# Loading stage of a chunked GRU: zero matmuls ahead of the first x, the first unit in halves of k, the late x converted in halves and in another order

## The edit

Eight more zero matmuls run after the six that open the banks, and four more between the two halves of unit 0. Unit 0 makes all three products of the first half of k, and then those of the second. All units of Z take the product with w_lo ahead of the one with x_lo. The late x is converted in two halves of k instead of at once; ScalarE and VectorE convert the last quarter of Z's weights behind the emptying of units 0 and 1 instead of ahead of it, and VectorE converts the late x ahead of its small preparations and the opening seeds. The matmul that allows the seeds is now the last of the four between the halves. `x_split_of` gives the number of the conversion that a block k of a part needs.

```diff
--- before.py
+++ after.py
@@ -93,6 +93,7 @@
 SLOTS = 6
 BLOCK = KT * DIM
 
+WARM_BEFORE, WARM_BETWEEN = 8, 4
 W_ORDER = [Z, C, R, P_BLOCK, H_BLOCK + R, H_BLOCK + Z, H_BLOCK + C]
 ARRIVALS = [("w", Z), ("w", C), ("w", R), ("w", P_BLOCK), ("past", 0), ("w", H_BLOCK + R), ("w", H_BLOCK + Z), ("w", H_BLOCK + C),
             ("past", 1), ("past", 2), ("past", 3)]
@@ -291,6 +292,11 @@
 
         EARLY, LATE, ALL = slice(0, OWN_FOLD), slice(OWN_FOLD, OWN_LEN), slice(0, KT)
         X_PIECES = [(EARLY, slice(*HALVES[0])), (EARLY, slice(*HALVES[1])), (LATE, ALL)]
+        X_SPLITS = [(phases, slice(*ks)) for phases in (EARLY, LATE) for ks in HALVES]
+
+        def x_split_of(part, k):
+
+            return part * len(HALVES) + k // HALF + 1
 
         UNITS = [(g, part, m) for g, part in ((Z, 0), (Z, 1), (C, 0), (R, 1), (C, 1), (R, 0)) for m in range(KT)]
         STARTING = UNITS.index((R, 0, 0))
@@ -514,13 +520,14 @@
                 nc.scalar.activation(w_hi[:, Z, :, outs], staged(0)[:, :, outs], ACT.Copy, scale=W_SCALE).then_inc(w_hi_ready, 1)
 
             def split_x(i):
-                act.wait_ge(x_own_loaded[i], 16)
-                nc.scalar.activation(x_hi[:, X_PIECES[i][0], X_PIECES[i][1]], x_own[:, X_PIECES[i][0], X_PIECES[i][1]], ACT.Copy, scale=X_SCALE).then_inc(x_hi_ready, 1)
+                phases, ks = X_SPLITS[i]
+                act.wait_ge(x_own_loaded[min(i, OWN_PARTS)], 16)
+                nc.scalar.activation(x_hi[:, phases, ks], x_own[:, phases, ks], ACT.Copy, scale=X_SCALE).then_inc(x_hi_ready, 1)
 
             split_first(0)
             split_x(0)
             split_x(1)
-            for m in range(1, KT):
+            for m in range(1, KT - 1):
                 split_first(m)
             act.wait_ge(bias_ready, 1)
 
@@ -531,11 +538,13 @@
                 seed(1, g)
 
             keep(0)
+            split_first(KT - 1)
             split_x(2)
+            keep(2)
+            split_x(3)
             act.wait_ge(banks_opened, 1)
             seed_pass(0, 0)
             seed_pass(0, 1)
-            keep(2)
             split_w(C)
             keep(4)
             keep(6)
@@ -662,8 +671,8 @@
                 nc.vector.tensor_reduce(peaks[:, PEAKS - 1:PEAKS], h0_scaled[:], AX.X, ALU.max, apply_absolute_value=True).then_inc(peak_ready, 1)
 
             def split_x(i):
-                phases, ks = X_PIECES[i]
-                dve.wait_ge(x_own_loaded[i], 16)
+                phases, ks = X_SPLITS[i]
+                dve.wait_ge(x_own_loaded[min(i, OWN_PARTS)], 16)
                 dve.wait_ge(x_hi_ready, i + 1)
                 nc.vector.scalar_tensor_tensor(x_lo[:, phases, ks], x_own[:, phases, ks], X_SCALE, x_hi[:, phases, ks], ALU.mult, ALU.subtract).then_inc(x_lo_ready, 1)
 
@@ -801,16 +810,18 @@
             split_x(1)
             dve.wait_ge(small_loaded, 32)
             nc.vector.tensor_scalar(bias_seed[:], bias, SUM_SCALE, None, ALU.mult).then_inc(bias_ready, 1)
-            for m in range(1, KT):
+            for m in range(1, KT - 1):
                 split_first(m)
             dve.wait_ge(bias_ready, 1)
             keep(1)
+            split_first(KT - 1)
+            split_x(2)
+            split_x(3)
             prepare()
+            keep(3)
             dve.wait_ge(banks_opened, 1)
             past_seed_next(-1, Z)
             past_seed_next(-1, C)
-            split_x(2)
-            keep(3)
             split_w(C, 0)
             keep(5)
             split_w(C, 1)
@@ -1062,7 +1073,19 @@
                     last = nc.tensor.matmul(bank, zeros[:, 0:P], zeros[:], start=True, stop=True, skip_group_check=True)
                 return last
 
-            open_banks([bank[:, 0:KT * OWN] for bank in own_banks + past_banks]).then_inc(banks_opened, 1)
+            open_banks([bank[:, 0:KT * OWN] for bank in own_banks + past_banks])
+            open_banks([own_banks[R][:, 0:KT * OWN]] * WARM_BEFORE)
+
+            def x_products(u, weights, x, x_ready, ks, w_ready, first=False, final=False):
+
+                g, part, m = UNITS[u]
+                phases, outs = slice(part * OWN_FOLD, (part + 1) * OWN_FOLD), slice(m * P, (m + 1) * P)
+                for k in ks:
+                    pe.wait_ge(*w_ready(k))
+                    pe.wait_ge(x_ready, x_split_of(part, k))
+                    last = nc.tensor.matmul(x_banks[u % 2], weights[:, g, k, outs], x[:, phases, k, :],
+                                            start=first and k == 0, stop=final and k == KT - 1, skip_group_check=True)
+                return last
 
             def x_unit(u):
 
@@ -1070,17 +1093,24 @@
                 if u >= 2:
 
                     pe.wait_ge(x_kept[u % 2], u // 2)
-                phases, outs = slice(part * OWN_FOLD, (part + 1) * OWN_FOLD), slice(m * P, (m + 1) * P)
-                pe.wait_ge(w_hi_ready, m + 1 if g == Z else highs_to(g))
-                for k in range(KT):
-                    pe.wait_ge(x_hi_ready, len(X_PIECES) if part else k // HALF + 1)
-                    nc.tensor.matmul(x_banks[u % 2], w_hi[:, g, k, outs], x_hi[:, phases, k, :], start=k == 0, stop=False, skip_group_check=True)
-                for k in range(KT):
-                    pe.wait_ge(x_lo_ready, len(X_PIECES) if part else k // HALF + 1)
-                    nc.tensor.matmul(x_banks[u % 2], w_hi[:, g, k, outs], x_lo[:, phases, k, :], start=False, stop=False, skip_group_check=True)
-                for k in range(KT):
-                    pe.wait_ge(w_lo_ready, m + 1 if g == Z else lows_to(g) - (k < HALF))
-                    last = nc.tensor.matmul(x_banks[u % 2], w_lo[:, g, k, outs], x_hi[:, phases, k, :], start=False, stop=k == KT - 1, skip_group_check=True)
+                highs = lambda k: (w_hi_ready, m + 1 if g == Z else highs_to(g))
+                lows = lambda k: (w_lo_ready, m + 1 if g == Z else lows_to(g) - (k < HALF))
+                if u == 0:
+
+                    for half, ks in enumerate(HALVES):
+                        x_products(u, w_hi, x_hi, x_hi_ready, range(*ks), highs, first=True)
+                        x_products(u, w_lo, x_hi, x_hi_ready, range(*ks), lows)
+                        last = x_products(u, w_hi, x_lo, x_lo_ready, range(*ks), highs, final=True)
+                        if half == 0:
+                            open_banks([own_banks[R][:, 0:KT * OWN]] * WARM_BETWEEN).then_inc(banks_opened, 1)
+                elif g == Z:
+                    x_products(u, w_hi, x_hi, x_hi_ready, range(KT), highs, first=True)
+                    x_products(u, w_lo, x_hi, x_hi_ready, range(KT), lows)
+                    last = x_products(u, w_hi, x_lo, x_lo_ready, range(KT), highs, final=True)
+                else:
+                    x_products(u, w_hi, x_hi, x_hi_ready, range(KT), highs, first=True)
+                    x_products(u, w_hi, x_lo, x_lo_ready, range(KT), highs)
+                    last = x_products(u, w_lo, x_hi, x_hi_ready, range(KT), lows, final=True)
                 last.then_inc(x_summed, 1)
```

## The computation

```
comb = [x_t, h]
z = sigmoid(comb @ Wz + bz);  r = sigmoid(comb @ Wr + br)
h_cand = tanh([x_t, r*h] @ Wh + bh)
h_new = (1-z)*h + z*h_cand                 # the step's output
h_next = tanh(h_new @ Wp + bp) if (t+1) % 4 == 0 and t < T-1 else h_new
out = x + all h_new
```

## Where the time went without the edit

| what | value |
|---|---|
| time, median of 3 runs | 238.46 us (237.9 to 238.63) |
| time of the profiled execution | 238.85 us |
| its span on the slowest core (core 5) | 237.0 us |
| spans of all cores | 234.4 to 237.0 us |
| busy on core 5: TensorE, VectorE, ScalarE | 216.9 us (92%), 184.6 us (78%), 154.1 us (65%) |
| DMA, mean busy share from 12 to 30 us | 0.93 to 1.01 |

### Its profile

How to read it: one execution, slowest core, us unless ns; L and a number is a source line. 1 busy time by engine, 2 the same in 40 slices (tenths; PEclk the granted TensorE clock), 3 DMA queues, 4 the chain that set the end, 5 groups by cost and what they waited for, 6 DMA issues and landing times.

```text
span 237.0 us, 13084 instructions; the slowest of 8 cores (234.4 to 237.0 us)
## 1 busy us (share of the span) xinstructions
PE 216.9 (92%) x5852; PEld 205.3 (87%) x5852; DVE 184.6 (78%) x418; ACT 154.1 (65%) x385; POOL 32.3 (14%) x47
## 2 busy tenths in 40 slices
PE   2399979999989998999999999999999999889894
PEld 1178768889989998899899989999999999889893
DVE  0466569868997887889866876988878887888886
ACT  3465787567778886987865764775547656476641
POOL 0000000021222222243100000000013321133110
PEclk9999999999999999999999999999999999999999
DMA  5999999100000000000000000000000000200020
GB/s 97 225 279 337 329 325 317 75 4 3 3 3 6 3 6 4 4 6 3 6 3 6 4 3 6 3 6 3 7 3 4 6 3 6 93 6 3 3 73 22
DMA packets 5529, 13.57 MB, mean 57 GB/s; under 512 B 608, under 2 KB 3808, under 8 KB 4704
## 3 DMA queue, kind: packets, MB, share of 16 engines
q1 hardware_dynamic: 5184, 12.70, 17.4%
q10 hardware_dynamic: 288, 0.01, 0.1%
HBM read 11.66 MB, written 1.05 MB: 54 GB/s over the span
## 4 chain that ended last, share of the span: by engine, by line
PE 70%; DVE 9%; DMA 8%; ACT 4%; SPq 4%; issue 4%; DVEq 0%
PE own_bank L967 36%; PE past_bank L967 27%; DMA ring<-x_past_in 8%; PE spare L967 2%; SPq L373 2%; DVE peaks L682 2%; PE spare L1077 2%; PE spare L1083 2%; PE spare L1080 2%; DVE h_hi L720 1%; DVE taken L714 1%; ACT cand L448 1%; SPq L386 1%; SPq L375 1%; ACT w_store L437 1%
## 5 line engine op out<-in xcount | busy, mean ns | idle before, releaser
L967 PE MATMUL own_bank<-h_hi,w_store 128*128 128x65 f16 x1392 | 51.3, 193 | 4.1 <-DVE h_hi L751 1.6
L967 PEld LDWEIGHTS own_bank<-h_hi,w_store 128*128 128x128 f16 x1392 | 46.2, 97 | 5.5 <-issue 5.3
L967 PE MATMUL past_bank<-past_hi,w_store 128*128 128x64 f16 (+2 forms) x1008 | 46.2, 200 | 0.5 <-issue 0.4
L967 PEld LDWEIGHTS past_bank<-past_hi,w_store 128*128 128x128 f16 x1008 | 39.8, 98 | 0.8 <-issue 0.7
L491 ACT ACTIVATE own_bank<-x_sums 128x260 f32<-128x260 f32 x84 | 32.4, 392 | 4.4 <-DVE x_sums L643 2.4
L967 PE MATMUL past_bank<-past_h,w_store 128*128 128x64 f16 x912 | 34.3, 194 | 0.3
L967 PEld LDWEIGHTS past_bank<-past_h,w_store 128*128 128x128 f16 x912 | 30.3, 98 | 0.8 <-issue 0.4
L967 PE MATMUL own_bank<-rh_hi,w_store 128*128 128x65 f16 x688 | 25.4, 193 | 0.7 <-DVE rh_hi L698 0.5
L967 PEld LDWEIGHTS own_bank<-rh_hi,w_store 128*128 128x128 f16 x688 | 23.0, 97 | 1.4 <-issue 1.2
L448 ACT ACTIVATE cand<-own_bank 128x260 f32<-128x260 f32 x28 | 10.8, 385 | 18.0 <-PE own_bank L967 18.0
L411 POOL TENSOR_TENSOR past_zh<-past_z,past_h 128x256 f32<-128x256 f32 x13 | 8.8, 678 | 95.7 <-ACT past_z L459 95.7
(11 more groups left out here) (100 smaller groups left out, 376.9 us busy)
## 6 DMA issues: line engine op xcount, KB each, us to landing
ring<-w_in SPq DMA_DIRECT2D x6, 1024.0 KB, 14.5
ring<-x_past_in SPq DMA_DIRECT2D x4, 780.0 KB, 11.5
ring<-w_in SPq DMA_DIRECT2D x4, 256.0 KB, 8.1
x_own<-x_own_in SPq DMA_DIRECT2D x2, 272.0 KB, 7.6
x_own<-x_own_in SPq DMA_DIRECT2D x1, 544.0 KB, 7.9
out<-y SPq DMA_DIRECT2D x1, 512.0 KB, 3.3
out<-y SPq DMA_DIRECT2D x1, 384.0 KB, 3.4
out<-y SPq DMA_DIRECT2D x1, 128.0 KB, 1.7
```

The costliest lines, as they stand in the source:

```text
L967: return nc.tensor.matmul(dst, weights, v, start=False, stop=True, skip_group_check=True)
```

## On the chip

The kernel now needs 0.73% more time.

| | before | after |
|---|---|---|
| median time, runs side by side on one chip | 238.55 us (237.9 to 238.64) | 240.14 us (239.38 to 240.28) |
| the same comparison in a later session | 237.39 us | 238.83 us |
| profiled execution: its time, its span on the slowest core | 238.85, 237.0 us (core 5) | 239.38, 237.6 us (core 4) |
| instructions on that core | 13084 | 13375 |

The ratio of after to before is 1.0073, 95% interval 1.0052 to 1.0094; in the later session 1.0059 (1.0040 to 1.0079). The change makes the kernel slower by 1.4 to 1.6 us. All ratios here compare fast runs alone and aren't the quotients of the medians beside them, from which they differ by up to 0.14%; three runs of the later comparisons, at 256 to 258 us and a lower granted clock, are left out of them.

What follows compares the result with a forecast made beforehand. The slowest core was taken to be bound by the first past block's transfer and gain nothing; if its late landing was bad luck, other runs gain 0.5 us: 238.46 minus 0.5 was given as 237.9 us, between 236.7 and 239.1.

Steps and rivals of the forecast that it cites:

- A unit costs 1.39 us after the change as before: Units on TensorE at the higher clock level: 1.39 us each, unit 1 too instead of 2.48 us.
- TensorE gets to unit 2 some 2.0 us earlier: Start of unit 2: zero matmuls bring the higher clock level from about 9 us; TensorE some 2.0 us ahead.
- One term of the sum: End of unit 0: about 0.9 us earlier, with its second half of k arriving at about 10.8 us.
- The other, 1.09 us from a quicker unit 1: Unit 1 on TensorE: 1.39 instead of 2.48 us at the higher clock level.
- Of the lead, 0.5 us comes through on cores where no transfer limits: Where ScalarE's queue limits at the first past block, a third to a half of 1.4 us may be kept.
- The gate that it named there, the low half of C's weights: Units of C wait for it; its second piece starts at 22.24 us, takes 1.22 us; about 1.4 us of lead left.
- the first past block, the gate that the prediction had named: Ahead of unit 12: its transfer lands at 29.34 us on the slowest core, which gains nothing, 1.4 us more idle.
- The strongest way to slower: the clock falls in the longer idle time ahead of unit 12: Idle grows from 1.7 to about 3.1 us, TensorE's clock falls, next two units cost 2.2 us more: 240.6 us.
- The conversions in halves cost nothing: They add only one more instruction to ScalarE and VectorE each, in time that these spend waiting.

## Review

### Why the prediction was wrong

The main cause of the measured loss: the change doubles the semaphore waits ahead of the matmuls of the x units (a unit is 12 matmuls of 272 columns; 24 units make the products of x with the weights). A weight load carries one wait in this trace; the second becomes an instruction of its own in TensorE's queue, with a record of 51 ns. TensorE's queue has 515 such instructions instead of 251. They space the matmuls by 126 ns instead of 116, with a distance of 155 to 280 ns every eighth time, and 134 ns as the mean of units 6 to 13. The second waits put alone into the kernel before made it 1.0061 times as long (1.0042 to 1.0079); the change with them taken out took 0.9996 times the time before (0.9976 to 1.0016). The change as it was: 1.0073 and, again, 1.0059.

- **A unit costs 1.39 us after the change as before.** This failed, and it is the step that decided. The prediction took this price from the kernel before, and the only cost that it counted for the change was one more instruction on ScalarE and one on VectorE; the 264 added waits on TensorE it put at nothing, without a reason. By the traces the price of units 2 to 13 is 1.39 us with single waits, and with double ones 1.5 to 1.7 us (in two of the three traces with double waits, some cores kept 1.39 us in units 2 to 5). On one chip, over the mean of the cores, the changed kernel starts 0.83 us ahead at unit 2, level at unit 6, 0.95 us behind at unit 12 and 1.9 us behind at the first step of the recurrence behind unit 19; the time after that is nearly the same (192.3 and 192.0 us).
- **TensorE gets to unit 2 some 2.0 us earlier.** The mechanism was right: with single waits and the zero matmuls the x products ran 116 ns apart from the start of unit 1 on seven of eight cores, the higher level, and without the zeros unit 1 started at 227 ns on seven. The granted clock is 1.00 in the profile of both, so the level is read from the spacing: 272 columns in 226 ns is 1.2 GHz. The Trainium skill ("TensorE: Matmul & The Clock Gate", "Back-to-back issue gap") gives for the isolated gap of two matmuls columns over 1.2 GHz, and columns over 2.4 GHz plus 2.5 ns, an estimate of 227 and 116 ns here; the trace agrees with both, in a stream with a weight load ahead of each matmul. The size was off: 0.83 us as a mean of the cores. One term of the sum held: unit 1 started 0.93 us earlier, where 0.9 was expected. The other, 1.09 us from a quicker unit 1, gave nothing: from the start of unit 1 to that of unit 2 the kernel before needs 2.1 us as a mean of the cores of this chip, not the 2.48 of one core that the sum took, and the changed kernel 2.2 (1.4 to 2.8 by core and execution). Unit 2 waits there for the emptying of unit 0, behind the conversion of a quarter of Z's weights that had waited 1.47 us for its transfer on the core looked at. Taking only the zeros out of the kernel with single waits moved unit 2 by 0.2 us.
- **Of the lead, 0.5 us comes through on cores where no transfer limits.** (238.46 minus 0.5 is 238.0 us, not 237.9.) Nothing measurable came through: with single waits the ratio is 0.9996, and the forecast gain of 0.2% lies at the edge of its interval. Transfers stop the lead in two more places. First at unit 6, which waits for the emptying of unit 4; that stands in ScalarE's order behind the conversion of C's weights, which waits for their transfer (with single waits TensorE was idle there for 0.4 to 1.2 us on all cores). The prediction had not seen this gate, since in the kernel before the emptying ended 0.4 us, as a mean, ahead of TensorE's arrival. The gate that it named there, the low half of C's weights, which was to leave 1.4 us, never came into play: the lead at unit 8, the first of C, was 0.5 us at most as a mean of the cores, and unit 8 has no idle time ahead of it in any trace. With single waits and units 4 and 5 emptied ahead of that conversion, units 6 and 8 started 0.5 us earlier than in the kernel before on the same chip, and unit 12 started 0.2 us later: the lead was gone at the first past block, the gate that the prediction had named, where seven of eight cores waited 0.4 to 2.6 us, and the time was 1.0021 of the one before (0.9997 to 1.0046). The zeros, halves and order buy time ahead of a stage whose end is set by when data arrive, and the change makes none of these data arrive earlier.
- **The strongest way to slower: the clock falls in the longer idle time ahead of unit 12.** Slower it was, but not in this way. The second waits leave no idle time there. Where the idle time did grow, in that kernel with single waits and units 4 and 5 emptied first, it was 2.56 us on one core, and the next four matmuls took 0.47 us to the following group, 117 ns each: the higher level was kept, as on the other seven cores (117 ns in unit 12).
- **The conversions in halves cost nothing.** Not contradicted: the change with single waits, which has them, takes the time before.

The records of the waits have to be read with care: one is 51 ns long, but the next weight load starts 76 ns after it. By the Trainium skill ("Perfetto Trace Analysis", "Sequencer-only Instruction (DRAIN, etc)") the profiler reports only the execution of an instruction in the sequencer, and neither its wait nor the spreading of its semaphore update; the trace agrees in so far as 25 ns beside the record are spent with each, on what it doesn't tell.

### What to carry to other kernels

Count the waits in a diff like instructions: a second one ahead of every matmul cost nothing here where the matmuls stood 227 ns apart, and it made 134 ns of 116, since wait and weight load took the queue 126 ns, and more every eighth time. It cost nothing either as long as the queue had a lead. Ask for each semaphore value once, not again ahead of every matmul. Compare the number of matmuls in a stretch, or their distance, not the busy share, which read 7.99 of 8.00 us in the kernel before and 8.00 in the changed one. And before a lead is bought at the start of a loading stage, follow each engine's order to the first instruction that waits for a transfer: an emptying behind such an instruction holds the whole lead.

### What was not expected of the hardware

- The second waits don't cost in every unit. In both kernels with two waits, units 14 and 15 and the last four, 20 to 23, ran at 116 to 122 ns a matmul, and units 12 and 13 at 129 to 140. The units that kept about 116 ns follow long rows of 64- or 65-column matmuls without waits, 29 ns apart. So does unit 16, which ran at 116 ns in one of the two kernels and at 116 to 139 by core in the other. The records show why. The kernels with two waits have 288 waits of this kind, one for each matmul of the units, so each can be set beside its weight load. In units 6 to 13 (core 1 of the changed kernel, later session) the wait stands 76 ns ahead of its weight load every time: TensorE takes each matmul as soon as the queue has it. Ahead of the first weight load of unit 14 it stands 484 ns, among the narrow matmuls before it. From there the lead shrinks, by 10 ns at most matmuls, which is what 126 is above 116, to 211 ns at the end of unit 14 and to 76 ns at the ninth matmul of unit 15. So the queue runs ahead of TensorE among the narrow matmuls, and a unit pays for its second waits only when this lead is used up. The same is seen in the kernel before with two waits: behind unit 1, at 227 ns a matmul, five of its cores ran 23 to 45 matmuls in a row at about 116 ns from unit 2 on. No run changed the lead by itself.
- With the second waits every eighth distance between matmuls of units 6 to 13 (in the kernel before with two waits, every eighth or sixteenth) is 155 to 280 ns instead of 126, and without them none is. The pause is in the queue, not in TensorE: in unit 14, where TensorE keeps its pace, the lead shrinks by 59 ns there instead of 10. Neither its period nor its length is explained by any run.
